# Set-up rebuilt, and the MLP's second product as three f16 products of high and low parts, behind the next group's first product

**Profile.** How to read it: one execution, slowest core, us unless ns; L and a number is a source line. 1 busy time by engine, 2 the same in 40 slices (tenths; PEclk the granted TensorE clock), 3 DMA queues, 4 the chain that set the end, 5 groups by cost and what they waited for, 6 DMA issues and landing times.

```text
span 188.0 us, 3791 instructions
## 1 busy us (share of the span) xinstructions
PE 165.9 (88%) x1428; PEld 87.5 (47%) x1428; DVE 118.4 (63%) x310; ACT 103.9 (55%) x161; POOL 72.2 (38%) x107
## 2 busy tenths in 40 slices
PE   7622599994899999999999999996999999999892
PEld 2222237431243435454354535443437848577482
DVE  6429977545763978979798898985652635214111
ACT  2121203136937978988888897973975053260500
POOL 3029505141296632608044041629795870000000
PEclk9975555699559999999999999999999999999997
DMA  2672000004720000000000000000000010000101
GB/s 39 172 212 75 30 5 0 2 3 148 268 62 3 3 0 3 0 0 5 3 0 3 0 2 3 0 3 0 0 5 0 0 63 3 31 32 0 66 0 63
DMA packets 5527, 6.15 MB, mean 33 GB/s; under 512 B 936, under 2 KB 5186, under 8 KB 5508
## 3 DMA queue, kind: packets, MB, share of 16 engines
q1 hardware_dynamic: 5230, 5.59, 9.6%
q10 hardware_dynamic: 278, 0.31, 0.7%
HBM read 4.70 MB, written 1.19 MB: 31 GB/s over the span
## 4 chain that ended last, share of the span: by engine, by line
PE 62%; DVE 16%; ACT 7%; DMA 5%; issue 4%; POOL 3%; SPq 1%; DVEq 0%; ACTq 0%; POOLq 0%
PE ps_o L1288 13%; PE ps_o L1234 11%; PE ps_s L1270 8%; PE ps_s L1214 6%; DMA id<-in_ident 5%; PE ps_x L1136 4%; ACT pT L613 4%; PE ps_o L1243 3%; DVE nt L1353 2%; PE ps_x L1123 2%; POOL z L477 2%; PE ps_o L1086 2%; PE ps_x L1129 2%; PE ps_x L1125 2%; PE ps_x L1124 2%
## 5 line engine op out<-in xcount | busy, mean ns | idle before, releaser
L613 ACT ACTIVATE pT<-ps_s 128x1024 f32<-128x1024 f32 x64 | 63.3, 1019 | 14.0 <-PE ps_s L1214 8.4
L1234 PE MATMUL ps_o<-pT,v 128*32 128x256 f32 x512 | 39.9, 407 | 0.5 <-ACT pT L613 0.3
L1214 PE MATMUL ps_s<-qT,kT 32*128 32x256 f16 x256 | 25.4, 282 | 2.9 <-ACT pT L613 2.6
L1288 PE MATMUL ps_o<-w_sb,hT 128*128 128x144 f32 (+1 forms) x160 | 25.8, 304 | 0.5 <-ACT hT L663 0.5
L1288 PEld LDWEIGHTS ps_o<-w_sb,hT 128*128 128x128 f32 (+1 forms) x160 | 21.2, 188 | 4.8 <-ACT hT L663 0.7
L663 ACT ACTIVATE hT<-ps_s 128x512 f32<-128x512 f32 (+1 forms) x20 | 11.0, 554 | 20.7 <-PE ps_s L1270 20.7
L400 POOL TENSOR_TENSOR qg<-qn,gbc 128x288 f32<-128x288 f32 x8 | 7.5, 932 | 38.5 <-DVE qn L808 27.9
L1234 PEld LDWEIGHTS ps_o<-pT,v 128*32 128x32 f32 x512 | 12.0, 111 | 15.0 <-issue 8.3
L1214 PEld LDWEIGHTS ps_s<-qT,kT 32*128 32x128 f16 x256 | 7.4, 93 | 24.2 <-issue 12.7
L368 POOL TENSOR_SCALAR z<-xall,mv,rstd 128x144 f32<-128x144 f32 x14 | 14.4, 1033 | 6.5 <-DVE rstd L1357 6.5
L477 POOL TENSOR_SCALAR z<-xall,mv,rstd 128x144 f32<-128x144 f32 x16 | 13.4, 847 | 6.6 <-DVE rstd L1357 6.6
(11 more groups left out here) (158 smaller groups left out, 299.4 us busy)
## 6 DMA issues: line engine op xcount, KB each, us to landing
gates<-mod_rows SPq DMA_DIRECT2D x8, 216.0 KB, 4.2
out<-yo SPq DMA_DIRECT2D x3, 288.0 KB, 2.2
xall<-in_x SPq DMA_DIRECT2D x1, 720.0 KB, 12.0
wm<-in_w_mod SPq DMA_DIRECT2D x1, 324.0 KB
xall<-in_x SPq DMA_DIRECT2D x1, 288.0 KB, 9.5
out<-yo SPq DMA_DIRECT2D x2, 144.0 KB, 1.8
w_f<-in_w SPq DMA_DIRECT2D x1, 243.0 KB
wq_f<-in_w_qkv ACTq DMA_DIRECT2D x1, 182.2 KB
```

Source lines behind the costliest of these rows:

```text
L613: nc.scalar.activation(pT[(n * U + u) % NP][:].rearrange("p g n -> p (g n)"), ps_s[:, 2 * (u % 2):2 * (u % 2) + 2, :].rearrange("p a n -> ...
L1214: mm = nc.tensor.matmul(ps_s[:, 2 * (u % 2) + a, half * N:(half + 1) * N], kT[n % 2][rows, j, i * P:(i + 1) * P], qT[n % 2][rows, j, :], s ...
L1234: mm = nc.tensor.matmul(ps_o[SLOT * g:SLOT * (g + 1), n % 2, jj * N:(jj + 1) * N], v[n % 2][:, at:at + SLOT], pT[(n * U + u) % NP][:, g, : ...
L1288: mm = nc.tensor.matmul(ps_o[:, n, i * H:(i + 1) * H], hT[k % 2][own, f, at:at + P], w2_sb[own, f, :], start=(f == 0), stop=(f == NF - 1))
```

**Timings so far.**

- time, median of 3 runs: 193.31 us (191.84 to 193.88)
- the profiled execution: 189.82 us, span 188.0 us
- mean granted TensorE clock: 0.904
- TensorE busy: 165.9 us (88%)
- VectorE, ScalarE, GpSimd busy: 118.4, 103.9, 72.2 us
- chain that ended last: TensorE 62%, VectorE 16%, ScalarE 7%, DMA 5%, GpSimd 3%
- `mlp_out` matmuls (L1288), f32, 160: 25.8 us busy, 304 ns mean
- gelu (L663), 20: 11.0 us busy, 554 ns mean
- granted clock in stretches of 5 us: 1.00 to 10 us; 0.70 at 10 to 15; 0.50 from 15 to 35; 0.91 at 35 to 40; 1.00 at 40 to 45
- TensorE busy in the same, 150 to 175 us: 5.00 of each 5.00 us

**Computes.**

```python
B, N, _ = x.shape                               # 8, 256, 144
mod = jax.nn.swish(c) @ w_mod + b_mod
sh_msa, sc_msa, g_msa, sh_mlp, sc_mlp, g_mlp = jnp.split(mod, 6, axis=1)
xn = _ln(x) * (1 + sc_msa[:, None, :]) + sh_msa[:, None, :]
qkv = (xn @ w_qkv + b_qkv).reshape(B, N, 3, NH, HD).transpose(2, 0, 3, 1, 4)
q, k, v = _ln(qkv[0], g_q), _ln(qkv[1], g_k), qkv[2]
attn = jax.nn.softmax(jnp.einsum('bhqd,bhkd->bhqk', q, k) * HD ** (-0.5), axis=-1)
o = jnp.einsum('bhqk,bhkd->bhqd', attn, v)
o = o.transpose(0, 2, 1, 3).reshape(B, N, H) @ w_proj + b_proj
x = x + g_msa[:, None, :] * o
xn2 = _ln(x) * (1 + sc_mlp[:, None, :]) + sh_mlp[:, None, :]
h = jax.nn.gelu(xn2 @ w1 + b1, approximate=True)
x = x + g_mlp[:, None, :] * (h @ w2 + b2)
```

**Change tried.** Set-up. The two gain vectors are loaded once as rows and spread over the partitions by a small matmul. SyncE waits for the first loads (identity, first half of `w_mod`, QKV weights) before it issues the others. The one-hot rows of `z3`, made half by GpSimd and half by ScalarE from the identity, are made by ScalarE alone. Clearing `v` goes from VectorE to GpSimd. The 20 warm matmuls become 6 and 8, and the 8 and 4 later ones go. The bias rows of the MLP's first weight move from the set-up to the end of the loop's iteration 6; the statistics of the remaining sequences move into the loop.

MLP. `w2` and the gelu's result are split into f16 high and low parts: the gelu is computed twice, once into f16 and once into f32, and VectorE subtracts. `mlp_out` issues three f16 matmuls where it issued one f32 matmul. `hidden(k+1)` goes ahead of `mlp_out(k)`, and two of the four `transpose_z2` go into the last iteration.

```diff
         sh23 = sb("sh23", [R3 + 1, 2, SLOT])
-        gqk = sb("gqk", [P, 2, HD])
+        gqk = sb("gqk", [1, 2, HD])
+        one_row = sb("one_row", [1, P])
+        hotc = sb("hotc", [KQ, B])
+        gall = sb("gall", [P, 2 * HD])
         gp = sb("gp", [P, HD])
...
         w1_3 = sb("w1_3", [KQ, MLP], F16)
-        bm_f = sb("bm_f", [KQ, MLP])
         w2_sb = sb("w2_sb", [P, NF, H])
+        w2_hi = sb("w2_hi", [P, NF, H], F16)
+        w2_lo = sb("w2_lo", [P, NF, H], F16)
         wp = sb("wp", [P, 2, H])
...
         zlo2 = [sb(f"zlo2_{i}", [P, T * P], F16) for i in range(2)]
-        hT = [sb(f"hT{i}", [P, NF, T * P]) for i in range(2)]
+        h_hi = [sb(f"h_hi{i}", [P, NF, T * P], F16) for i in range(2)]
+        h_lo = [sb(f"h_lo{i}", [P, NF, T * P], F16) for i in range(2)]
+        h_all = [sb(f"h_all{i}", [P, T * P]) for i in range(3)]
         yg = sb("yg", [P, 2, I * H])
...
         first_stats = Stats(sem, "first_stats", range(I))
-        next_stats = Stats(sem, "next_stats", range(I, 3 * I))
-        rest_stats = Stats(sem, "rest_stats", range(3 * I, B * I))
+        next_stats = Stats(sem, "next_stats", range(I, 4 * I))
+        rest_stats = Stats(sem, "rest_stats", range(4 * I, B * I))
         gen_stats = Stats(sem, "gen_stats", range(I, B * I))
...
         gelued = sem("gelued")
+        h_split = sem("h_split")
+        w2_split = sem("w2_split")
+        w2_made = Steps(sem("w2_made"), "h0 h1 h2 h3 h4")
         y_pe = sem("y_pe")
...
 
+        def parts_of(S):
+
+            return (zhi[:], zlo[:]) if S is prep else (zhi2[0][:, 0:N], zlo2[0][:, 0:N])
+
         def is_later(b, S=prep):
...
             sp.dma_start(xall[:, 0, :], x[0].rearrange("(p i) c -> p (i c)", i=I)).then_inc(ld_x0, 16)
-            sp.dma_start(gqk[:, 0, :], g_q.rearrange("(o c) -> o c", o=1).broadcast_to([P, HD])).then_inc(ld_g, 16)
-            sp.dma_start(gqk[:, 1, :], g_k.rearrange("(o c) -> o c", o=1).broadcast_to([P, HD])).then_inc(ld_g, 16)
+            sp.dma_start(gqk[:, 0, :], g_q.rearrange("(o c) -> o c", o=1)).then_inc(ld_g, 16)
+            sp.dma_start(gqk[:, 1, :], g_k.rearrange("(o c) -> o c", o=1)).then_inc(ld_g, 16)
             sp.dma_start(wm[0:HT, :, 0:2 * H], w_mod[:, :, 0:2 * H]).then_inc(ld_wa, 16)
...
             sp.dma_start(id32[:], ident).then_inc(ld_id, 16)
-            sp.dma_start(xall[:, 1:3, :], x[1:3].rearrange("b (p i) c -> p b (i c)", i=I)).then_inc(ld_x1, 16)
+            sp.wait_ge(ld_id, 16)
+            sp.wait_ge(ld_wa, 32)
+            sp.wait_ge(ld_wq, 16 * 4)
             sp.dma_start(wm[0:HT, :, 2 * H:], w_mod[:, :, 2 * H:]).then_inc(ld_wb, 16)
-            load_rows(sp, w1_f, w1, ld_w1)
-            sp.dma_start(xall[:, 3:, :], x[3:].rearrange("b (p i) c -> p b (i c)", i=I)).then_inc(ld_x2, 16)
+            sp.dma_start(xall[:, 1:4, :], x[1:4].rearrange("b (p i) c -> p b (i c)", i=I)).then_inc(ld_x1, 16)
+            sp.dma_start(xall[:, 4:, :], x[4:].rearrange("b (p i) c -> p b (i c)", i=I)).then_inc(ld_x2, 16)
             sp.dma_start(b2_sb[:], b2.rearrange("(o c) -> o c", o=1).broadcast_to([B, H])).then_inc(ld_b2, 16)
+            load_rows(sp, w1_f, w1, ld_w1)
 
...
             thrice(0, SC_A)
-            pool.wait_ge(ld_id, 16)
-            nc.gpsimd.tensor_scalar(z3[BLOW:KQ, :, :], id32[BLOW:KQ, BLOW:KQ].unsqueeze(2).broadcast_to([B, B, N]), ONE, None,
-                                    ALU.mult).then_inc(pool_set.sem, 1)
-            pool.wait_ge(pool_set.sem, pool_set.after(0, "hot"))
+            for i in range(2):
+                if i == 0:
+                    pool.wait_ge(wm3_made, 2)
+                nc.gpsimd.memset(v[i][:], 0.0).then_inc(pool_set.sem, 1)
             pool.wait_ge(cleared.sem, cleared.after(0, "kst"))
...
             for i in range(2):
-                pool.wait_ge(cleared.sem, cleared.after(0, f"v{i}"))
+                pool.wait_ge(pool_set.sem, pool_set.after(0, f"v{i}"))
                 nc.gpsimd.memset(v[i][:, HALF:].rearrange("p (h s) -> p h s", s=SLOT)[:, :, HD:HD + 1], UNIT
...
                 nc.gpsimd.tensor_scalar(w1_t[:], w1_f[0:R3, 1, :], WS, lo3[:, 0:1], ALU.mult, ALU.mult).then_inc(w1_t_made, 1)
-                pool.wait_ge(bm_out, 2)
                 pool.wait_ge(w1_t_made, 1)
-                nc.gpsimd.tensor_copy(w1_3[BROW:KQ, :], bm_f[BROW:KQ, :]).then_inc(bm_parts.sem, 1)
-                pool.wait_ge(bm_parts.sem, bm_parts.after(0, "hi"))
-                nc.gpsimd.tensor_tensor(w1_3[BLOW:KQ, :], bm_f[BLOW:KQ, :], w1_3[BLOW:KQ, :], ALU.subtract).then_inc(bm_parts.sem, 1)
-                pool.wait_ge(bm_parts.sem, bm_parts.after(0, "lo"))
 
...
                 if n + 3 < B:
-                    if n == 0:
+                    if n == 1:
                         pool.wait_ge(rest_stats.root.sem, rest_stats.root.after(0, "rstd"))
...
                     late_weights()
+                if n == 3:
+                    pool.wait_ge(ld_w2, 16 * 10)
+                    for f in range(NF):
+                        nc.gpsimd.tensor_scalar(w2_hi[:, f, :], w2_sb[:, f, :], WS, None, ALU.mult).then_inc(w2_made.sem, 1)
                 if n == B - 2:
...
             x_roots(first_stats)
-            act.wait_ge(ld_id, 16)
-            nc.scalar.activation(z3[BROW:BLOW, :, :], id32[BROW:BLOW, BROW:BROW + B].unsqueeze(2).broadcast_to([BLOW - BROW, B, N]),
-                                 ACT.Copy, scale=ONE).then_inc(hot_high, 1)
+            act.wait_ge(set_dve.sem, set_dve.after(0, "hotc"))
+            nc.scalar.activation(z3[BROW:KQ, :, :], hotc[BROW:KQ, :].unsqueeze(2).broadcast_to([NS, B, N]), ACT.Copy, scale=ONE
+                                 ).then_inc(hot_set, 1)
             act.wait_ge(set_dve.sem, set_dve.after(0, "centred"))
...
                     act.wait_ge(S.qkv.sem, S.qkv.after(b - 1, "qkv"))
-                nc.scalar.activation(zhi[:], z_bank(b)[:, 0:N], ACT.Copy, scale=a1[:, ds(b, 1)]).then_inc(S.hi.sem, 1)
+                nc.scalar.activation(parts_of(S)[0], z_bank(b)[:, 0:N], ACT.Copy, scale=a1[:, ds(b, 1)]).then_inc(S.hi.sem, 1)
                 nc.scalar.activation(z3[0:R3, ds(b, 1), :].rearrange("p o n -> p (o n)"), z_bank(b)[0:R3, N:2 * N], ACT.Copy,
...
 
+            act.wait_ge(set_dve.sem, set_dve.after(0, "a13"))
+            act.wait_ge(pool_set.sem, pool_set.after(0, "z3"))
+            z_high(0, prep)
+
             with act.If(needs_max(act) == 1):
...
 
-            act.wait_ge(set_dve.sem, set_dve.after(0, "sh13"))
-            act.wait_ge(pool_set.sem, pool_set.after(0, "z3"))
-            z_high(0, prep)
             squares(0, prep)
...
             z_high(1, prep)
-            for f in range(2):
-                act.wait_ge(set_pe.sem, set_pe.after(0, f"bm{f}"))
-                nc.scalar.activation(bm_f[BROW:KQ, f * MLP // 2:(f + 1) * MLP // 2], ps_s[BROW:KQ, 2 + f, 0:MLP // 2],
-                                     ACT.Copy, scale=1.0 / ONE).then_inc(bm_out, 1)
             act.wait_ge(set_dve.sem, set_dve.after(0, "escale"))
...
                     exponentials(n, 0)
+                if n == 1:
+                    x_roots(rest_stats)
                 if n + 1 < B:
                     roots(n + 1, prep)
-                exponentials(n, 1)
+                if n:
+                    exponentials(n, 1)
                 if n + 1 < B:
...
                 exponentials(n, 2)
-                if n == 0:
-                    x_roots(rest_stats)
                 exponentials(n, 3)
...
                     squares(n + 2, prep)
+                elif n == B - 2:
+                    bias_high()
+
+            def bias_high():
+
+                for f in range(2):
+                    act.wait_ge(set_pe.sem, set_pe.after(0, f"bm{f}"))
+                    nc.scalar.activation(w1_3[BROW:KQ, f * MLP // 2:(f + 1) * MLP // 2], ps_x[BROW:KQ, f, 0:MLP // 2],
+                                         ACT.Copy, scale=1.0 / ONE).then_inc(bm_high, 1)
 
...
             squares(1, prep)
+            exponentials(0, 1)
             for n in range(B):
...
 
-            for k in range(NB):
+            def gelu(k):
+
                 if k >= 2:
...
                 for f in range(NF):
-                    act.wait_ge(hid_pe, NF * k + f + 1)
+                    m = NF * k + f
+                    act.wait_ge(hid_pe, m + 1)
                     cols = T * P if f < FL else N
-                    nc.scalar.activation(hT[k % 2][:, f, 0:cols], ps_s[:, (NF * k + f) % 4, 0:cols],
-                                         ACT.Gelu_apprx_tanh, scale=1.0 / UNIT).then_inc(gelued, 1)
-                if k + 1 < NB:
-                    z_high2(k + 1)
+                    bank = ps_s[:, m % 4, 0:cols]
+                    nc.scalar.activation(h_hi[k % 2][:, f, 0:cols], bank, ACT.Gelu_apprx_tanh, scale=1.0 / UNIT).then_inc(gelued, 1)
+                    if m >= 3:
+                        act.wait_ge(h_split, m - 2)
```

(226 more changed lines are left out.)

**After the run.** The edit saved 10.1% of the run time.

The changed kernel takes 170.31 us (median of 10 runs, 169.94 to 170.84) against 190.88 us for the kernel before (10 runs, 188.98 to 193.88). Five of those ten runs, and one of the four with the old order further down, were in a slower state, and ratios and differences go by the others, whose median for the kernel before is 189.40 us (188.98 to 189.92). The ratio is 0.8992, 95% interval 0.8973 to 0.901, so the changed kernel is faster by 10.1%, 19.1 us. The profiled execution took 170.74 us, span 168.9 us, where before it was 189.82 and 188.0 us.

What follows compares the result with a forecast made beforehand. It took the set-up as bound by a serial chain (loads, VectorE, half-clock matmuls) and the MLP by TensorE: 193.3 - 9.4 + 1 + 4.5 = 189.4, put at 188.5 us for shrinking short waits, between 182.5 and 193.5.

Steps and rivals of the forecast that it cites:

- The MLP's second product: MLP: 40 f32 matmuls take 6.27 us, 120 f16 ones 7.6 us; plus 1.3 us a group, plus 5.2 in all.
- The order's net: MLP: the new order hides 0.96 us for the last gelu; the doubled gelu may cost that much in first groups.
- The set-up's terms: Set-up: 12.4 us gained, 3 taken back for more matmuls at half clock, minus 9.4 us.
- The identity was to come 4 us earlier: Set-up: with the other loads held back, the identity lands some 4 us earlier.
- The 3.4 us for the one-hot rows: Set-up, first Newton step: moving the one-hot rows off GpSimd takes 3.4 us away.
- The warm matmuls: Set-up: eight warm matmuls, 3.01 us, gone from the chain; less warming means more matmuls at half clock.
- the 5.4 us listed as gone from the chain: Set-up: warm matmuls, 3.01 us, and MLP bias products, 2.4 us; 4 us counted, as q rows may not come much sooner.
- 3 taken back for half clock: Set-up: less warming leaves more matmuls at half clock, so 3 us of the 12.4 us are taken back.
- The loop was charged 1 us: Loop: bias products return at full clock, the w2 split sits on GpSimd and VectorE; plus 1 us.
- The start of the sum: Whole kernel: the time before the change, 193.3 us, from which the terms were summed to 189.4.
- short waits: Chain before the first scores: short waits shrink with it, so the likeliest time goes from 189.4 to 188.5 us.

**Why the prediction was wrong.**

The forecast was 188.5 us, from 182.5 to 193.5, and faster; the kernel took 170.3 us. The direction was right, the size was not. By stages of the two traces the change won 10.4 us up to the first exponential (forecast 9.4), 1.3 us in the loop (forecast 1.0 lost) and 7.4 us in the MLP (forecast 4.5 lost). Of the 18.2 us by which the time was missed, 11.9 are the MLP's.

**The MLP's second product was priced with a wrong count, and its sign came out wrong.** This is the step that failed. The prediction read 40 recorded f32 matmuls in 6.27 us as 40 calls of 157 ns and set against them 120 f16 matmuls of 63 ns, 7.6 us. The loops of the code make 20 calls: an f32 call is recorded as two matmuls, 314 ns in all, and an f16 call as one, so there are 60. The 60 took 4.59 us, 77 ns each. So the term was 1.7 us a group to the good instead of 1.3 us to the bad, 6.7 us won instead of 5.2 us lost: 11.9 us of the miss. The direct proof: with the product put back in f32 (one gelu, nothing split) and everything else kept, the kernel took 176.2 us, 5.9 us more, and the product 6.47 us a group.

The price of one f16 matmul was not the fault: those of 128 rows follow each other every 63 ns in the trace, and the 64-row ones with their changes of shape bring the mean to 77 ns. By the rows an f32 call costs 314 / 77 = 4.1 f16 ones. The Trainium skill ("FP8 and Floating Point Precision", section "TensorE Precision Notes") says that true FP32 makes four passes through the array; the durations agree, the record counts don't show them, as there are two.

**The order's net came out by luck, and what it guards against was not seen.** The prediction gave the order 0.96 us, the one wait for a gelu, and took part of that back for the doubled gelu: 0.7 us won beside the products. That is also what was measured, but 1.1 us of transposes moved from the MLP into the loop, and a wait of 1.0 us is still there, now for the doubled gelu of the second group. With the f16 products kept and the old order put back, the kernel took 180.6 us, 10.3 us more: TensorE waited 8.6 us for the split parts, and its granted clock fell to 0.77 of full in one stretch of 5 us. With the f32 product the new order would save about a microsecond, an estimate from the 0.96 us wait that no run tests; by that estimate f32 in the old order would take 177 us, so without the new order the cheaper product would have been a loss.

**The set-up's terms were about right, with one cause wrong.** The identity was to come 4 us earlier and came 4.6 us earlier. The prediction put it to the later loads alone. Without the wait that holds them back it came 2.5 us later than in the changed kernel; with only the two broadcast loads of the gain vectors put back, 2.9 us later and the whole kernel 2.5 us slower. The two effects overlap, as they add up to more than 4.6, and the identity's landing varies by 0.6 us between kernels with the same set-up; but the tiny loads weigh about as much as the large ones. The 3.4 us for the one-hot rows was right: with GpSimd writing them again the kernel took 173.6 us, 3.3 us more, and a VectorE operation was held for 3.5 us. With these two, the first Newton steps end 7.8 us sooner (9.39 us instead of 17.20).

**The warm matmuls netted nothing, as the prediction had it.** Of the 5.4 us listed as gone from the chain, 3.01 were eight of these matmuls on zeros; 4 us were counted, and 3 taken back for half clock. Put back, twelve of them delayed the first exponential by 0.7 us and more than gave it back by the squares of sequence 2, since the clock was full 10 us sooner: 169.8 us, no slower than 170.3. What the removed MLP bias products brought in the set-up was not tried by itself; from the transposes of k to the first exponential both kernels take 5.2 us, so no net gain shows there.

**The loop was charged 1 us and came out 1.3 us shorter.** At the squares of sequence 3 the changed kernel has won 2.6 us on top of the set-up, and it gives 1.2 us back from there to the MLP's start, close to the charge for the work moved in. What the prediction left out is the 2.6 us: the kernel before ran at a granted clock of 0.50 again from 46.5 to 56 us, from the end of a wait of TensorE of 2.4 us on, and the changed kernel does not. How much of the 2.6 us is the clock, and how much the statistics that VectorE did there for 2.9 us, stays open.

**The start of the sum.** It started at 193.3 us, the median of three runs; the comparison has the kernel before at 189.4 us. So 3.9 us of the 18.2 are no step of the reasoning; 11.9 are the MLP's, 2.3 the loop's, 1.0 the set-up's, less 0.9 that the forecast took off its sum for short waits.

**Main cause of the measured outcome.** The set-up is 10.4 us shorter up to the first exponential: 7.8 us of that by an identity that lands 4.6 us sooner and by one-hot rows that no longer hold VectorE up for 3.4 us. Runs confirm 3.3 us for the one-hot rows and 2.5 us for the broadcast loads, with 1.3 us, inside the interval, for the held-back loads. The MLP is 7.4 us shorter, 6.7 of it because three f16 products take 4.59 us a group where one f32 took 6.27, behind an order that keeps TensorE from waiting for them. Open are the last 2.6 us of the set-up (the bias products and statistics moved into the loop, and work moved behind the first product) and the split of the loop's 1.3 us.

**What to carry to other kernels.**

Before pricing a product from the count in a profile, divide that count by the calls that the code makes: an f32 call of this product is recorded twice and cost 4.1 f16 ones, so three f16 products of high and low parts won here, as the work that makes the parts had something to hide behind. Price that work first, as it doubled the gelu and cost 10 us in the wrong order. Look for stretches at half clock in the whole trace, not only at its start. In a set-up, look at the small scattered loads ahead of the one that is waited for, and at what GpSimd does while VectorE shows a short operation that takes microseconds.

**What the runs showed of the hardware that was not expected.**

- Twenty f32 matmul calls of 144 columns, 16 of 128 rows and 4 of 64: two records each, 314 ns a call. The f16 calls: one record each, 77 ns on the mean, 63 ns back to back at 128 rows.
- Two loads of 4.5 KB in 36-byte rows delayed a 64 KB load issued after them by 2.9 us.
- A VectorE operation of 40 x 8 elements took 3.53 us beside a GpSimd operation of 5.38 us, against 0.17 us without it; in two kernels the operation held was the next one with two operands in SBUF, a Newton step in one (3.57 us) and this one in the other.
- Twelve matmuls on zeros, about 4 us of TensorE, moved the granted clock of 30 to 35 us from 0.50 to 1.00 and cost nothing in the end (169.8 us against 170.3).
- In the kernel before, TensorE waited 2.44 us up to 46.52 us, and its granted clock was 0.50 from there to 56 us.
